# Attention scores of a two-layer block: three bf16 parts on 96 rows, or two fp32r parts with two heads on the two row halves

**Trace summary.** How to read it: one execution, slowest core, us unless ns; L and a number is a source line. 1 busy time by engine, 2 the same in 40 slices (tenths; PEclk the granted TensorE clock), 3 DMA queues, 4 the chain that set the end, 5 groups by cost and what they waited for, 6 DMA issues and landing times. The chain is left out here.

```text
span 1556.5 us, 25593 instructions
## 1 busy us (share of the span) xinstructions
PE 1438.2 (92%) x8536; PEld 1077.0 (69%) x8536; DVE 1160.4 (75%) x1582; ACT 624.5 (40%) x1094; POOL 741.8 (48%) x661
## 2 busy tenths in 40 slices
PE   4799999999999999999999989999378869999998
PEld 3578877787788778777877768777256635555557
DVE  5797898888988978988889854555668765766552
ACT  4344433444343443344433312453343315555551
POOL 3166667666766675675766542222646011222150
PEclk8899999999999999999999999999689989999999
DMA  5233233233223423332232225795635364555232
GB/s 184 83 129 96 93 111 102 93 111 115 101 103 100 128 88 94 108 119 94 84 115 84 72 86 216 260 405 200 209 113 180 104 187 127 151 150 159 67 98 82
DMA packets 92254, 202.52 MB, mean 130 GB/s; under 512 B 13520, under 2 KB 27664, under 8 KB 91792
## 3 DMA queue, kind: packets, MB, share of 16 engines
q1 hardware_dynamic: 88416, 189.20, 36.5%
q0 software_dynamic: 3760, 12.32, 2.4%
HBM read 169.29 MB, written 36.19 MB: 132 GB/s over the span
## 5 line engine op out<-in xcount | busy, mean ns | idle before, releaser
L929 DVE SCALAR_TENSOR_TENSOR ss_cv<-ss_pp,ss_cpar,ss_cv 128x511 f32<-128x511 f32 (+2 forms) x288 | 214.7, 746 | 29.2 <-ACT ss_cv L779 21.9
L949 DVE TENSOR_TENSOR_SCAN ss_Lm<-ss_daz,ss_id 128x1024 f32<-128x1024 f32 x64 | 196.4, 3068 | 0.4
L72 PE MATMUL ss_pp<-xT,wx 128*128 128x512 f32 x384 | 159.3, 415 | 13.4 <-PEq L61 8.6
L73 PE MATMUL ss_pp<-xT,wx 128*128 128x512 f32 x384 | 151.0, 393 | 0.0
L74 PE MATMUL ss_pp<-xT,wx 128*128 128x512 f32 x384 | 150.8, 393 | 0.0
L2265 ACT ACTIVATE fi_PT<-fi_p 128x512 f32<-128x512 f32 x160 | 93.6, 592 | 102.5 <-PE fi_p L2140 101.9
L1097 POOL TENSOR_TENSOR ss_CD<-ss_din,ss_Cc 128x1024 f32<-128x1024 f32 x48 | 119.9, 2498 | 20.8 <-ACT ss_Cc L799 20.8
L1124 POOL TENSOR_TENSOR ss_rstd<-ss_var,ss_half 128x1 f32<-128x1 f32 x64 | 67.4, 1053 | 116.8 <-DVE ss_var L1008 116.3
L1111 POOL TENSOR_TENSOR ss_z<-ss_zf,ss_z 128x512 fp32r<-128x512 f32 x64 | 102.5, 1601 | 28.3 <-ACT ss_z L845 28.3
L72 PE MATMUL ss_pt<-ss_wo,ss_z 128*128 128x512 f32 x256 | 108.0, 422 | 2.3 <-POOL ss_z L1111 2.3
L779 ACT ACTIVATE ss_cv<-ss_pp,ss_cpar 128x512 f32<-128x512 f32 x96 | 74.0, 771 | 87.0 <-PE ss_pp L74 87.0
(11 more groups left out here) (371 smaller groups left out, 3754.4 us busy)
## 6 DMA issues: line engine op xcount, KB each, us to landing
ss_daz<-daz_dram SPq DMA_DIRECT2D x64, 512.0 KB, 3.7
ss_stage<-w_pieces SPq DMA_DIRECT2D x102, 256.0 KB
ss_din<-din_dram SPq DMA_DIRECT2D x48, 512.0 KB, 5.2
mo_raw_gu<-w_gu SPq DMA_DIRECT2D x34, 512.0 KB, 5.7
mo_raw_dn<-w_dn SPq DMA_DIRECT2D x35, 256.0 KB, 7.3
y_dram<-x SPq DMA_DIRECT2D x31, 256.0 KB, 6.5
fi_QK<-q_stack SPq DMA_DIRECT2D x16, 384.0 KB, 5.4
fi_QK<-k_stack SPq DMA_DIRECT2D x16, 384.0 KB, 6.9
```

What stands on the lines that cost most here:

```text
L72: pe.matmul(out, lhs[0], rhs[0], start=start, stop=False)
L73: pe.matmul(out, lhs[0], rhs[1], start=False, stop=False)
L929: dve.scalar_tensor_tensor(cv[:, m % 2, i:], pp[:, m % 2, :L - i], cpar[:, m, KC - 1 - i:KC - i], cv[:, m % 2, i:], ALU.mult, ALU.add).the ...
L949: dve.tensor_tensor_scan(Lm[:, j % 2, :], daz[:, j % 2, :], id8[:].rearrange("p h t -> p (h t)"), 0.0, ALU.mult, ALU.add).then_inc(scan, 1)
```

**Old kernel.**

| what | us |
|---|---|
| time, median of 3 runs (1558.74 to 1561.44) | 1559.04 |
| the profiled execution's own time | 1558.34 |
| its span in the profile | 1556.5 |
| PE busy in the span | 1438.2 |
| DVE busy | 1160.4 |
| ACT busy | 624.5 |
| the 40 us from 1240: PE busy, DVE busy | 25.07, 28.03 |
| the 40 us from 1280: PE busy, DVE busy | 40.00, 23.64 |
| the 40 us from 1360: PE busy, DVE busy | 39.70, 25.62 |

**Computes.**

```python
q, k, v = (proj(wq), proj(wk), proj(wv))          # 32 heads of 16, per head
q = _apply_rope(q, sin, cos)
k = _apply_rope(k, sin, cos)
scores = jnp.einsum('bnth,bnsh->bnts', q, k) * (1.0 / math.sqrt(h))
causal = jnp.tril(jnp.ones((T, T), dtype=bool))
scores = jnp.where(causal, scores, -jnp.inf)
attn = jax.nn.softmax(scores, axis=-1)
out = jnp.einsum('bnts,bnsh->bnth', attn, v)
out = out.transpose(0, 2, 1, 3).reshape(B, T, C)
return jnp.einsum('btc,dc->btd', out, wo)
```

**Modification.** q and k are split into two fp32r parts (three products, 3 x 16 = 48 rows) in place of three bf16 parts (six products, 96 rows). A unit's four heads lie as two pairs: one head of a pair on partitions 0 to 50, the other on 64 to 114, so each pair's products stand next to each other in TensorE's order, on the two row halves and into the two PSUM banks of the pass. Both passes now go by slots of two banks: TensorE waits until both banks are free and fills both. The mask is added once for each bank, 128 or 256 columns at a time. The identity and the mask in bf16, the first two pieces of the down projection's weights and the q and k stacks of the first three units are made and loaded in `qkv_phase`; the rows of -1 come by DMA. In a slot TensorE does the first pass, the down projection's matmuls, the second pass, and then values (those of the previous unit all in the first two slots of five).

```diff
-RUNS = (3, 2, 1)
+RUNS = (2, 1)
...
+def load_unit(sp, QK, q_stack, k_stack, w, done):
+
+
+    UB, SB = HN // HU, QK.shape[1]
+    b, m = w // UB, w % UB
+    for x, src in enumerate((q_stack, k_stack)):
+        rows = src[b, m // 2].rearrange("a (d h) t -> (a d) h t", d=HD)
+        for o in range(2):
+            h = m % 2 * HU + o
+            sp.dma_start(QK[P // 2 * o:P // 2 * o + KB, w % SB, x].bitcast(F32), rows[:, h:h + HU - 1:2, :]).then_inc(done, 16)
...
-        parts = sb("parts", [P, 2, 3, L], BF16)
+        parts = sb("parts", [P, 2, 2, L], F32R)
...
-                    src = parts[:, n % 2, 0:r] if i == 0 else parts[:, n % 2, 3 - r:4 - r].to_broadcast([P, r, L])
+                    src = (parts[:, n % 2, 0:r] if i == 0 else parts[:, n % 2, 2 - r:3 - r].to_broadcast([P, r, L])).bitcast(F32)
...
+            sp.wait_ge(qr_d, N)
+            for k in range(2):
+                sp.dma_start(t1[:, k, :], w_ab[k]).then_inc(ld_a[k], 16)
+            sp.dma_start(t2[:, 0, 0:2 * P], mask_dram).then_inc(ld_m, 16)
+            sp.wait_ge(proj, N)
+            sp.wait_ge(wl_d[1], 1)
+            for i in range(2):
+                sp.wait_ge(st[i], 16 * len(RUNS) * N // 2)
+            for w in range(3):
+                load_unit(sp, QK, q_stack, k_stack, w, ld_qk)
...
+            sp.wait_ge(ld_qk, 16 * 4 * 3)
...
-            def second_part(n):
-                act.wait_ge(r1_d, n + 1)
-                act.activation(parts[:, n % 2, 1, :], r1[:, n % 2, :], ACT.Copy).then_inc(p2_d, 1)
...
+            for k in range(2):
+                act.wait_ge(ld_a[k], 16)
+                act.activation(wa[0][:, k, :], t1[:, k, :], ACT.Copy).then_inc(ah_d, 1)
...
+            for k in range(2):
+                pool.wait_ge(ah_d, k + 1)
+                pool.tensor_tensor(wa[1][:, k, :], t1[:, k, :], wa[0][:, k, :].bitcast(F32), ALU.subtract).then_inc(al_d, 1)
...
-            def first_rest(n):
+            def second_part(n):
                 dve.wait_ge(p1_d, n + 1)
-                if n >= 2:
-                    dve.wait_ge(p3_d, n - 1)
-                    dve.wait_ge(p2_d, n - 1)
-                dve.tensor_tensor(r1[:, n % 2, :], qr[:, n % 2, :], parts[:, n % 2, 0, :], ALU.subtract).then_inc(r1_d, 1)
-
-            def third_part(n):
-                dve.wait_ge(p2_d, n + 1)
-                dve.tensor_tensor(parts[:, n % 2, 2, :], r1[:, n % 2, :], parts[:, n % 2, 1, :], ALU.subtract).then_inc(p3_d, 1)
+                dve.tensor_tensor(parts[:, n % 2, 1, :], qr[:, n % 2, :], parts[:, n % 2, 0, :].bitcast(F32), ALU.subtract).then_inc(p2_d, 1)
...
+            dve.wait_ge(ld_m, 16)
+            for x in range(2):
+                dve.tensor_copy(maskb[:, :, x, :], t2[:, 0, 0:2 * P].rearrange("p (a c) -> p a c", c=P)).then_inc(const_d, 1)
...
-            h = 2 * (s // 5)
-            return [[(h, 0)], [(h + 1, 0)], [(h, 1), (h, 3)], [(h + 1, 1), (h + 1, 3)], [(h, 2), (h + 1, 2)]][s % 5]
+            o, kind = s % 2, s // 2
+            if kind == 4:
+                return [(o, 2), (2 + o, 2)]
+            g = kind // 2
+            return [(2 * g + o, 3), (2 * g + o, 1)] if kind % 2 else [(2 * g + o, 0)]
...
-                for i in range(3):
-                    sp.dma_start(QS[w % SB][KB + i:KB + i + 1, :, :], nparts[i * HU:(i + 1) * HU, w % 2, :]).then_inc(ldm[w % SB], 16)
+                for o in range(2):
+                    sp.dma_start(QK[P // 2 * o + KB:P // 2 * o + KR, w % SB, 0].bitcast(F32), nparts[6 * o:6 * o + 6, :]).then_inc(ldm[w % SB], 16)
...
-            def maxima(w, s):
-
-                q, n = w % SB, BK * w + s
-                if s == 0:
-                    pe.wait_ge(ldq[q], 16 * 2 * (w // SB + 1))
-                if n >= 2:
-                    pe.wait_ge(mx_d, n - 1)
+            def masked(dst, which, done):
+
+                for d in dst:
+                    pe.matmul(d, identb[:], maskb[:, which, 0:d.shape[1], :], start=False, stop=True).then_inc(done, 1)
+
+            def diagonal(p, kind, first):
+
+                blocks = p.rearrange("p (a c) -> p a c", c=P)
+                if kind == 4:
+                    return blocks[:, 0 if first else 1:4:2, :]
+                if kind % 2:
+                    return blocks[:, 0:2, :] if first else blocks[:, 0:4:3, :]
+                return blocks[:, 0:1, :] if first else blocks[:, 3:4, :]
+
+            def maxima(w, slot):
+
+                q, n = w % SB, BK * w + 2 * slot
+                if slot == 0 and w >= 3:
+                    pe.wait_ge(ldq[q], 16 * 4 * ((w - 3) // SB + 1))
+                pe.wait_ge(mx_d, n)
                 at = 0
-                for h, j in bank(s):
-                    i, c = TH - 1 - j, L - j * P
-                    pe.matmul(p1[:, n % 2, at:at + c], QS[q][0:KB, h, tile(i)], KS[q][0:KB, h, 0:c], start=True, stop=False)
+                for e in range(len(bank(2 * slot))):
+                    for o in range(2):
+                        h, j = bank(2 * slot + o)[e]
+                        i, c = TH - 1 - j, L - j * P
+                        pe.matmul(p1[:, o, at:at + c], QK[half(o, KB), q, 0, h // 2, tile(i)], QK[half(o, KB), q, 1, h // 2, 0:c],
+                                  start=(e == 0), stop=False)
                     at += c
-                    last = pe.matmul(p1[:, n % 2, at - P:at], identb[:], maskb[:, 0, :], start=False, stop=True)
-                last.then_inc(s1, 1)
+
+            def mask_maxima(slot):
+                masked([diagonal(p1[:, o, :], slot, False) for o in range(2)], 0, s1)
 
             def turn_maxima(w):
                 pe.wait_ge(part_d, 4 * (w + 1))
                 pe.wait_ge(np_d, w)
                 for i in range(TH):
-                    last = pe.matmul(px[0:3 * HU, tile(i)], parts[:, w % 2, i].rearrange("p a h -> p (a h)"), identb[:],
+                    last = pe.matmul(px[0:3 * HU, tile(i)], parts[:, w % 2, i].rearrange("p o a g -> p (o a g)"), identb[:],
                                      start=True, stop=True)
                 last.then_inc(mt, 1)
 
-            def scores(v, s):
-
-                q, n = v % SB, BK * v + s
-                if s == 0:
-                    pe.wait_ge(ldm[q], 48 * (v // SB + 1))
-                if n >= 2:
-                    pe.wait_ge(ex_d, n - 1)
+            def scores(v, slot):
+
+                q, n = v % SB, BK * v + 2 * slot
+                if slot == 0:
+                    pe.wait_ge(ldm[q], 32 * (v // SB + 1))
+                pe.wait_ge(ex_d, n)
                 at = 0
-                for h, j in bank(s):
-                    c = L - j * P
-                    pe.matmul(p2[:, n % 2, at:at + c], KS[q][:, h, tile(j)], QS[q][:, h, j * P:L], start=True, stop=False)
-                    last = pe.matmul(p2[:, n % 2, at:at + P], identb[:], maskb[:, 1, :], start=False, stop=True)
+                for e in range(len(bank(2 * slot))):
+                    for o in range(2):
+                        h, j = bank(2 * slot + o)[e]
+                        c = L - j * P
+                        pe.matmul(p2[:, o, at:at + c], QK[half(o, KR), q, 1, h // 2, tile(j)], QK[half(o, KR), q, 0, h // 2, j * P:L],
+                                  start=(e == 0), stop=False)
                     at += c
-                last.then_inc(s2, 1)
+
+            def mask_scores(slot):
+                masked([diagonal(p2[:, o, :], slot, True) for o in range(2)], 1, s2)
...
-            pe.wait_ge(const_d, 2)
             for w in range(2):
-                for s in range(BK):
+                for s in range(BK // 2):
                     maxima(w, s)
-                    if w == 1 and s == 5:
+                    mask_maxima(s)
+                    if w == 1 and s == 3:
                         turn_maxima(0)
-                    if s % 2 and s < 2 * KD:
-                        down(w, s // 2)
-            pe.wait_ge(rows_d, 1)
+                    if s < KD:
+                        down(w, s)
+            for o in range(2):
+                pe.wait_ge(rows_d[o], 16 * SB)
             for v in range(NU):
                 steps = [(f, u, k) for f, u in fill.get(v, ()) for k in range(KD)]
                 if v == NU - 1:
                     steps = [("o", i, k) for k in range(2) for i in range(TH, TT)]
-                for s in range(BK):
+                for s in range(BK // 2):
                     if v + 2 < NU:
                         maxima(v + 2, s)
-                    if s == 4 and v + 1 < NU:
+                        mask_maxima(s)
+                    for f, u, k in steps[2 * s * len(steps) // BK:2 * (s + 1) * len(steps) // BK]:
+                        down(u, k) if f == "d" else output(u, k)
+                    scores(v, s)
+                    mask_scores(s)
+                    if s == 2 and v + 1 < NU:
                         turn_maxima(v + 1)
-                    scores(v, s)
-                    if 1 <= s <= TH and v:
-                        values(v - 1, s - 1)
```

(92 more changed lines are left out.)

41 lines of the change are left out of this document (16 added, 25 removed).

**After the run.** Slower: a run takes 0.63% more time than it did.

| what | us |
|---|---|
| time before, median of 5 runs (1558.18 to 1561.44) | 1559.04 |
| time after, median of 5 runs (1567.04 to 1573.23) | 1568.41 |
| ratio, 95% interval | 1.0063, 1.0044 to 1.0082 |
| span of the profiled execution, before and after | 1556.5, 1566.3 |

A forecast was written before the change was run, and what follows sets the result against it. The prediction took TensorE, without gaps that matter, to bound the attention loop at 13.4 us a unit. Its sum was 1559 - 14 + 2 - 8 - 6 = 1533 us, with 1514 to 1550 us holding 8 times in 10.

The forecast's parts named there:

- the work ahead of the attention: Before the attention loop: -8 us from the dropped fill and mask conversion, -6 us from the q and k items.
- The stretch from the first pass to the first values: Two leading first passes, already at VectorE's pace, were to lose their overlap: +2 us.
- the 15 units of four heads: Attention loop: 12.4 us a unit expected, 1.0 less, counted over 14 units: -14 us.
- TensorE's work per unit of four heads falls from 13.4 to about 11.1 us: Attention loop: row halves at once save 2.1 us of 4.2 us products a unit, fewer mask matmuls perhaps 0.2.
- Waits behind pairs: Attention slots: banks filled and freed together make a serial loop near 2.1 us a slot, so 12.4 us a unit.
- the two leading first passes: Ahead of the first values: already at VectorE's pace, they lose their overlap, +2 us; slots near 2.1 us.
- The early work: Ahead of the loop: the 6.88 us fill of the -1 rows and the mask's conversion go away, -8 us.
- The two-part items: q and k items: one subtraction, one copy and one of three DMAs go, 0.35 us for each of 16, -6 us.
- The rival that named the sign: Attention units: 32 unoverlapped fp32r loads take 6.2 us, a unit some 15 us, time 1569 us; slower: 0.07.

**Why the prediction was wrong.**

**The outcome and its main cause.** 1533 us were forecast, 1568.4 were measured, 9.4 us more than before. The cause is the new form and order of the score products. With only the early preparation made, and products, passes and order left as they were, the kernel took 1546.6 us: 12 us less than before and 21.8 less than the full change, although the full change also shortens the q and k items. The fp32r products on two row halves save TensorE no time at full clock (4.55 us in a unit of four heads, 4.51 before); the banks freed in pairs add about 1 us of waits to a unit (idle 1.10 us, 0.16 before), which nothing pays for; and TensorE is more often granted 1.2 GHz.

**Where the 35 us between forecast and result lie.** In the profiled executions the work ahead of the attention gained 19.9 us where 14 were forecast. The stretch from the first pass to the first values lost 13.9 us where 2 were forecast, and the 15 units of four heads lost 13.6 us where the forecast had them gain 14. That last difference, 28 us, is the largest.

**The step that failed: TensorE's work per unit of four heads falls from 13.4 to about 11.1 us.** It counted columns only: two halves at once, half the time, 2.1 us saved. Measured, TensorE's work without its idle time is 13.2 us in a unit before and after. The halves do run at once. With both heads put on one half, a pair of 512 columns took 1.15 us at 1.2 GHz, against 0.73 us on two halves at the same clock. But at full clock the pair still took 0.43 us to the start of its masks, which is what two bf16 products of 96 rows in a row took before (2 x 0.21). Half of the 0.43 us is the columns; most of the rest is the fp32r weight load, 0.18 us, which is not hidden at the head of the pair, behind full-array matmuls. With the same halves in bf16, where a load takes 0.094 us, the pair took 0.32 us, the products of a unit 3.24 instead of 4.55 us, a full-clock unit 13.13 instead of 14.20 us, and the kernel 1540.3 us: 28.1 us less. That run changes nothing in the order, only the width of the data. How much of the 28.1 us comes through the clock and how much through the loads themselves was not separated; the unit at full clock, 1.07 us lower, is load and not clock, and the early stretch, whose clock rose from 0.62 to 0.87, is in part clock.

The Trainium skill, page "TensorE: Matmul & The Clock Gate", section "The mechanism", says that a weight load overlaps matmuls in flight only where the row group differs. The trace agrees in part: the mask's full-array load waits 0.24 us for the pair to pass. It disagrees for full-array matmuls in a row, whose loads of 0.19 us use the same rows and yet are hidden (0.23 us from start to start). Its section "Weight-path perf modes" says that the fast weight load is on for 128 columns of a type other than fp32; here the load took 0.094 us in bf16 and 0.184 us in fp32r.

**Waits behind pairs.** The forecast gave a unit 12.4 us with 11.1 us of work, so 1.3 us of slack for banks that are filled and freed in pairs. That was near: 1.10 us of idle time were measured in a full-clock unit, most of it one wait of 0.5 to 1.5 us for ScalarE ahead of the scores of each unit's first slot (a slot is two banks), where no other work had been dealt. Since TensorE's work had not shrunk, the wait came on top of 13.2 us, and it is nearly the whole of the 1 us by which a full-clock unit is longer than before. Moving one step of the down projection there gave full-clock units of 13.50 us at the least and 14.02 in the median, and 1560.7 us in all, 7.8 us less, of which 4.6 us lie in the 15 units. So the products explain why the gain is missing, and the waits why a full-clock unit got worse than before. That the waits come of freeing banks in pairs was not tested by itself: no run frees them singly with the new products.

In the two leading first passes the forecast had the slot right, about 2.1 us: the first four started at 1239.13, 1241.18, 1243.33 and 1245.36 us, while the clock was full. But ten slots of 2.1 us are 21 us, 3 more than the 17.7 of before and not the 2 of the sum, and 6 more than the 15.3 us that the old passes took at full clock, in the kernel with the early preparation alone. Measured were 24.4 us, as the clock fell, and 22.0 with the clock held full by unused products.

**The clock was missing from the sum.** From 1240 to 1280 us TensorE was granted 0.62 of full speed after the change and 0.83 before, where 12 us without TensorE work stood ahead of the pass. With 34 unused full-array products dealt into this stretch the clock was 1.00 there and the kernel 8.8 us faster, so a part of the loss that the trace first shows as slow matmuls comes by way of the clock, from what TensorE does in the stretch. Having work is not the whole of it: with all score products on one half of the rows TensorE was busy 119.81 of 120 us and the clock 0.50 throughout. With the masks on half the rows as well, a full-clock unit was shorter (13.54 instead of 14.20 us), but the clock from 1280 to 1400 us was 0.86 instead of 0.97, and the kernel took 1572.1 us, no less than the changed one. Whether the rows in use or the time without work lowered the clock in these last two comparisons was not separated: TensorE was also busy for less of those 120 us, 107 against 111.

**What was right.** The early work: 8 us were forecast, and with it alone the first pass started 10.3 us earlier and the kernel was 12 us faster. The two-part items: 6 us were forecast; the first pass started another 9.6 us earlier in the full change than with the early preparation alone (1239.1 against 1248.8 us), and the waits of ScalarE for stores fell from 23.4 to 3.6 us. The 9.6 us are not the items' alone: with the early preparation alone the clock from 1200 to 1240 us was 0.91, in the full change 1.00, which by itself is up to some 4 us (an estimate, 0.09 x 40), and starts differ by up to 3 us between kernels that are the same up to there. Both gains were given back behind the start.

**The rival that named the sign.** A price of 1569 us had been put on fp32r loads that do not overlap each other, 6.2 us a unit. The number is near the measured one by accident of its terms: the two loads of a pair do overlap, and what costs is an exposed load at the head of each of ten groups a unit, 10 x 0.18 = 1.8 us, about as much as the halves save, with the waits and the clock on top. Slower than before was given a chance of 7%, too little for a case in which every pair is fenced by full-array work on both sides.

**What stays open.** The units that carry twelve steps took 17.65 and 18.51 us after and 18.26 and 19.06 before, so there the change gains; why was not tried. The last 2.2 us, behind the last values, were not traced to one cause.

**What to carry to other kernels.**

Before halving the columns of a product, count what stands beside them. Between full-array products, add for every group of row-half pairs one whole load of the data's type and the way back to the full array, and compare with what serial full-array products cost in a row, with their loads hidden. Here that sum came out even in fp32r (4.55 against 4.51 us a unit) and 1.3 us better in bf16; longer runs on the halves were not tried. When banks are freed in pairs, look for the slot in which nothing stands between two passes. Read the granted clock of the stretch beside its busy time, before and after: a change that leaves TensorE thinner work can lose there what it wins in columns, and work won at the start should be booked only once the stretch behind it keeps its length.

**What the runs showed of the hardware.**

- TensorE can be busy all the time and have half its clock. With every score product on 48 or 51 of the 128 rows, one after the other, the engine was busy 119.81 of 120 us at a granted clock of 0.50 for the whole loop; the same products as pairs on both halves had 0.97 there.
- Full-array products whose results nobody reads, 34 of 512 columns, raised the granted clock between the first pass and the first values from 0.65 (43.9 us) to 1.00 (37.2 us), and the kernel was 8.8 us faster with them.
- Two products of 512 columns on the two row halves run at once: 0.73 us at 1.2 GHz, against 1.15 us on the same half.
- A weight load of 128 columns took 0.094 us in bf16 and 0.184 us in fp32r, with 48 or 51 rows alike; two fp32r loads on different row halves took 0.18 to 0.19 us together.
- Full-array fp32r matmuls of 512 columns followed each other in 0.23 us with their loads of 0.19 us hidden. A pair on the halves started 0.32 us behind such a matmul and its load was not hidden; the full-array load behind the pair waited 0.24 us.
